# Layer 2 of a graph network aggregated by target chunks, with the work on finished tiles between its pieces

## The diff under test

Layer 2's aggregate goes chunk by chunk of targets instead of source tile by source tile, in two banks for each chunk, and waits for the first chunk's sources pair by pair. Products, mix, norms, transposes and the last layer's products of the tiles of a finished chunk are put between pieces of the next chunk. The last layer's first pass begins when the first two pairs of unit rows are there; its first eight steps alternate with the work on the remaining tiles. PSUM banks are dealt out by tables. The fillers at these places are gone. The addition of the last bias moves from pass 0 to pass 1, ahead of the finish of pass 0, and the diagonal is removed tile by tile. Loops over the steps are unrolled on ScalarE and VectorE.

```diff
+        P2_BANK = (6, 7, 6, 7, 6, 7)
+        TH_BANK = (0, 1, 4, 5, 4, 5)
+        P3_BANK = (0, 1, 3, 4, 3, 4)
+        TN_BANK = (3, 2, 5, 3, 5, 3)
+
+        def pair(r):
+
+            return range(2 * r, min(2 * r + 2, T))
+
+        def pair_cols(a, r):
+
+            k = len(pair(r))
+            return fm(a)[:, :, 2 * r * P:(2 * r + k) * P]
+
+        def pair_bank(bank, r):
+
+            return ps[:, bank, 0:F * 2 * P].rearrange("p (f n) -> p f n", f=F)[:, :, 0:len(pair(r)) * P]
...
             norm_apply(2, split=True)
-            copy_aggregate(agg_done, 2, ga)
-
-            norm_apply(3)
-            act.wait_ge(tr_copied, 4 * TR)
-            for t in range(T):
-                act.wait_ge(hn_mm, t + 1)
-                act.activation(l3_tile(t), ps[:, t % 4, 0:D], ACT.Copy).then_inc(hn_copied, 1)
-            for r in range(TR):
-                act.wait_ge(tr_done, 4 * TR + r + 1)
-                k = min(2, T - 2 * r)
-                act.activation(fm(h_hi)[:, :, 2 * r * P:(2 * r + k) * P],
-                               ps[:, 6 + r % 2, 0:F * 2 * P].rearrange("p (f n) -> p f n", f=F)[:, :, 0:k * P],
-                               ACT.Copy).then_inc(hi_done, 1)
-            for p in range(len(PASSES)):
+
+            def copy_agg2(c):
+
+                act.wait_ge(agg2_done, c + 1)
+                act.activation(part(ga, 0, c), ps[:, 2 * c, 0:CH[c][1]], ACT.Copy).then_inc(agg2_act, 1)
+
+            def copy_product3(r):
+
+                act.wait_ge(p3_mm, r + 1)
+                for t in pair(r):
+                    u = t - 2 * r
+                    act.activation(l3_tile(t), ps[:, P3_BANK[r], u * D:(u + 1) * D], ACT.Copy).then_inc(hn_copied, 1)
+
+            def high_part(r):
+
+                act.wait_ge(tn_mm, r + 1)
+                act.activation(pair_cols(h_hi, r), pair_bank(TN_BANK[r], r), ACT.Copy).then_inc(hi_done, 1)
+
+            def sim_exps(p, j0, j1):
+
                 w = pass_cols(p)[1]
-                with act.Fori(0, T) as j:
-                    if p == 0:
-                        act.wait_ge(tile_used, B3)
-                    else:
-                        act.wait_ge(tile_used, B3 + (p - 1) * T + j + 1)
+                for j in range(j0, j1):
+                    act.wait_ge(tile_used, B3 if p == 0 else B3 + (p - 1) * T + j + 1)
                     act.wait_ge(sim_mm, p * T + j + 1)
-                    act.activation(ring[:, ds(j * SW, w)], psf[:, ds((6 + (j + p) % 2) * 512, w)],
+                    act.activation(ring[:, j * SW:j * SW + w], ps[:, 6 + (p * T + j) % 2, 0:w],
                                    ACT.Exp).then_inc(sim_exp, 1)
+
+            copy_agg2(0)
+            norm_apply(3, groups=(0,))
+            copy_agg2(1)
+            copy_product3(0)
+            copy_product3(1)
+            norm_apply(3, groups=(1,))
+            copy_agg2(2)
+            high_part(0)
+            high_part(1)
+            copy_product3(2)
+            copy_product3(3)
+            sim_exps(0, 0, 2)
+            norm_apply(3, groups=(2,))
+            sim_exps(0, 2, 4)
+            high_part(2)
+            high_part(3)
+            sim_exps(0, 4, 7)
+            copy_product3(4)
+            copy_product3(5)
+            sim_exps(0, 7, 8)
+            high_part(4)
+            high_part(5)
+            sim_exps(0, 8, T)
+            for p in range(1, len(PASSES)):
+                sim_exps(p, 0, T)
...
-                if r >= 4:
-                    low_part(1, r - 4)
+                if r >= 3:
+                    low_part(1, r - 3)
                 dve.wait_ge(tr_copied, 2 * TR + r + 1)
                 round_stats(2, r)
-            for r in range(2, TR):
+            for r in range(3, TR):
                 low_part(1, r)
-            copy_aggregate(agg_done, 2, ga)
...
+            def copy_agg2(c):
+
+                dve.wait_ge(agg2_done, c + 1)
+                dve.tensor_copy(part(ga, 1, c), ps[:, 2 * c + 1, 0:CH[c][1]]).then_inc(agg2_dve, 1)
+
+            def mix(r):
+
+                dve.wait_ge(p2_mm, r + 1)
+                e = e_pair[r % 2]
+                for t in pair(r):
+                    u = t - 2 * r
+                    last = dve.scalar_tensor_tensor(e[:, u * D:(u + 1) * D], ps[:, P2_BANK[r], u * D:(u + 1) * D],
+                                                    dinv[:, t:t + 1], rowv[:, R_L2B:R_L2B + D], ALU.mult, ALU.add)
+                last.then_inc(p2_read, 1)
+                dve.wait_ge(p2_read, r + 1)
+                a, k = 2 * r * D, len(pair(r)) * D
+                link(dve.scalar_tensor_tensor(x[:, a:a + k], e[:, 0:k], 0.0, x[:, a:a + k], ALU.max, ALU.add))
+                round_stats(3, r)
...
+            copy_agg2(0)
+            mix(0)
+            mix(1)
+            copy_agg2(1)
+            copy_transposed(0)
+            copy_transposed(1)
+            mix(2)
+            mix(3)
+            square_norms(0)
+            square_norms(1)
+            norm_floor(0)
+            unit_rows(0)
+            copy_agg2(2)
+            rest(0)
+            rest(1)
+            copy_transposed(2)
+            copy_transposed(3)
+            mix(4)
+            mix(5)
+            square_norms(2)
+            square_norms(3)
+            norm_floor(1)
+            dve.wait_ge(diag_added, T)
+            on_diagonal(ndeg1, diag_removed, 0, 4)
+            edge_weights(0, 0, 1)
+            unit_rows(1)
+            edge_weights(0, 1, 3)
+            rest(2)
+            rest(3)
+            edge_weights(0, 3, 4)
+            copy_transposed(4)
+            copy_transposed(5)
+            on_diagonal(ndeg1, diag_removed, 4, 8)
+            edge_weights(0, 4, 6)
+            square_norms(4)
+            square_norms(5)
+            norm_floor(2)
+            on_diagonal(ndeg1, diag_removed, 8, T)
+            edge_weights(0, 6, 7)
+            unit_rows(2)
+            edge_weights(0, 7, 8)
+            rest(4)
+            rest(5)
+            edge_weights(0, 8, T)
+            for p in range(1, len(PASSES)):
                 edge_weights(p, 0, 5)
-                if p:
-                    finish_pass(p - 1)
-                else:
+                if p == 1:
+                    dve.wait_ge(h_done, 4 * T)
                     dve.tensor_tensor(x[:, :].rearrange("p (t d) -> p t d", d=D),
                                       x[:, :].rearrange("p (t d) -> p t d", d=D),
                                       rowv[:, R_L3B:R_L3B + D].unsqueeze(1).to_broadcast([P, T, D]), ALU.add)\
                        .then_inc(bias_done, 1)
+                finish_pass(p - 1)
                 edge_weights(p, 5, T)
             finish_pass(len(PASSES) - 1)
...
-            pe.wait_ge(tr_copied, 3 * TR)
-            keep_clock(8, 7)
             pe.wait_ge(diag_added, T)
-            aggregate(2)
-            pe.wait_ge(agg_copied, 6)
-            node_products(ga, W_L2, T)
-            keep_clock(10, 7)
-
-
-            to_feature_major(3, h, h_done, 3 * T)
-            pe.wait_ge(tr_copied, 4 * TR)
-            for t in range(T):
-                if t >= 4:
-                    pe.wait_ge(hn_copied, t - 3)
-                node_product(ps[:, t % 4, 0:D], ht, t, lambda f: weight(W_L3, f), D).then_inc(hn_mm, 1)
-            to_feature_major(4, ga, hn_done, 0)
-            pe.wait_ge(tr_copied, 5 * TR)
+
+            def aggregate2(c, j0, j1):
+
+                a, n = CH[c]
+                for j in range(j0, j1):
+                    if c == 0 and j % 2 == 0:
+                        pe.wait_ge(h16_done, TR + j // 2 + 1)
+                    for f in range(F):
+                        for half in (h_hi, h_lo):
+                            last = pe.matmul(ps[:, 2 * c + f, 0:n], half[:, j * D + f * P:j * D + (f + 1) * P],
+                                             at[:, j * W + a:j * W + a + n], start=j == 0 and half is h_hi,
+                                             stop=j == T - 1 and half is h_lo)
+                if j1 == T:
+                    last.then_inc(agg2_done, 1)
+
+            def product2(r):
+
+                c = 2 * r // 4
+                pe.wait_ge(agg2_act, c + 1)
+                pe.wait_ge(agg2_dve, c + 1)
+                if r >= 2:
+                    pe.wait_ge(p2_read, r - 1)
+                for t in pair(r):
+                    u = t - 2 * r
+                    last = node_product(ps[:, P2_BANK[r], u * D:(u + 1) * D], ga, t, lambda f: weight(W_L2, f), D)
+                last.then_inc(p2_mm, 1)
+
+            def pair_transposes(bank, src, r):
+
+                for f in range(F):
+                    for t in pair(r):
+                        a, u = t * D + f * P, t - 2 * r
+                        last = pe.transpose(ps[:, bank, f * 2 * P + u * P:f * 2 * P + (u + 1) * P],
+                                            src[:, a:a + P], ident[:, :])
+                return last
+
+            def transpose_h(r):
+
+                pe.wait_ge(h_done, 3 * T + min(2 * r + 2, T))
+                if r == 2:
```

(164 more changed lines are left out.)

## The computation

```python
h = jnp.maximum(_layernorm(x, axis=-1), 0.0)        # layer 2
dinv = jax.lax.rsqrt(node_degree)
a_norm = dinv * (adj + eye) * dinv
x = x + jax.nn.relu((a_norm @ h + h) @ W2 + b2)

h = jnp.maximum(_layernorm(x, axis=-1), 0.0)        # last layer
h = h @ weight
h_norm = h / jnp.maximum(norm(h, axis=1), 1e-8)
sim = h_norm @ h_norm.T
attn = softmax(sim + jnp.log(adj + 1e-8), axis=1)
x = x + attn @ h + bias
```

## The kernel as it stood

| quantity | us |
|---|---|
| time, median of 3 (lowest, highest) | 593.91 (591.34, 594.24) |
| the profiled execution: time, span | 594.84, 593.1 |
| span 426.7 to 452.3 (aggregate): TensorE busy | 25.54 of 25.60 |
| span 452.3 to 463.5 (products with W2): TensorE busy | 9.60 of 11.20 |
| span 463.5 to 483.0: TensorE busy, fillers among it | 17.07 of 19.50 |
| span 508 to 593: TensorE busy | 79.58 of 85.00 |
| whole span: TensorE, VectorE, ScalarE, GpSimd busy | 513.2, 383.7, 285.1, 147.8 |

### One profiled run, no edit

One profiled execution on the slowest core, in us unless ns is written; L12 is line 12 of the kernel. 1 busy time (PEld: TensorE's weight loads), 2 busy tenths in 40 slices (PEclk: granted clock), 3 DMA queues, 4 the chain that ended last, 5 costly groups with the idle time before them and its releaser, 6 DMA issues.

```text
span 593.1 us, 8191 instructions
## 1 busy us (share of the span) xinstructions
PE 513.2 (87%) x2255; PEld 310.8 (52%) x2255; DVE 383.7 (65%) x634; ACT 285.1 (48%) x332; POOL 147.8 (25%) x130
## 2 busy tenths in 40 slices
PE   1789399888868999999998899995798898999996
PEld 1445265435833444454455343355555885777784
DVE  4899749963946686878758863668602957442433
ACT  5461133201449999999557897361600332212121
POOL 5578819990211223141100000001200210000000
PEclk9989699998897999999999999998699999999998
DMA  8920000000004712481160678500000000000001
GB/s 308 404 71 0 0 0 1 0 1 0 1 1 181 292 54 82 168 344 51 47 235 0 228 258 300 199 1 0 1 0 1 1 1 0 1 1 27 28 0 42
DMA packets 15653, 49.41 MB, mean 83 GB/s; under 512 B 2370, under 2 KB 7436, under 8 KB 15628
## 3 DMA queue, kind: packets, MB, share of 16 engines
q1 hardware_dynamic: 15628, 49.09, 22.3%
HBM read 29.64 MB, written 19.44 MB: 83 GB/s over the span
## 4 chain that ended last, share of the span: by engine, by line
PE 55%; DVE 22%; issue 7%; ACT 3%; POOL 3%; DMA 2%; ACTq 1%; DVEq 1%; POOLq 0%; SPq 0%
PE ps L1388 13%; PE ps L1554 9%; PE ps L1482 7%; PE ps L1542 6%; PE ps L1178 5%; PE ps L1218 4%; PE ps L1246 4%; DVE sb_ring L748 4%; DVE sb_tt L741 3%; PE ps L1186 2%; DVE sb_stats L639 2%; POOL sb_shared L380 2%; DVE sb_ga L976 1%; DVE sb_bnst L903 1%; PE ps L1367 1%
## 5 line engine op out<-in xcount | busy, mean ns | idle before, releaser
L748 DVE TENSOR_TENSOR sb_ring<-sb_ring,sb_adj_t (+1 forms) x55 | 110.6, 2030 | 31.6 <-ACT sb_ring L503 25.9
L1388 PE MATMUL ps<-sb_ring,sb_vs 128*128 (+2 forms) x264 | 104.6, 554 | 10.3 <-DVE sb_ring L748 5.5
L1388 PEld LDWEIGHTS ps<-sb_ring,sb_vs 128*128 128x128 f32 x264 | 50.1, 193 | 62.9 <-issue 57.5
L495 ACT ACTIVATE sb_tt<-sb_frow,sb_f (+1 forms) x44 | 62.0, 1410 | 0.7 <-DVE sb_f L845 0.7
L503 ACT ACTIVATE sb_ring<-sb_tt (+1 forms) x44 | 58.1, 1319 | 5.8 <-issue 4.4
L1554 PE MATMUL ps<-sb_shared,sb_ring 128*128 128x257 f32 (+1 forms) x242 | 59.8, 382 | 1.0 <-DVE sb_ring L1113 1.0
L1113 DVE SCALAR_TENSOR_TENSOR sb_ring<-sb_adj_t,sb_epsv,sb_ring x44 | 25.2, 572 | 53.2 <-ACT sb_ring L618 52.5
L1246 PE MATMUL ps<-sb_ring,sb_vs 128*128 (+1 forms) x132 | 53.2, 561 | 4.5 <-POOL sb_vs L374 4.5
L417 POOL COPY sb_vs<-sb_h x44 | 29.1, 661 | 103.4 <-PE ps L1388 101.9
L618 ACT ACTIVATE sb_ring<-ps x44 | 19.9, 453 | 71.1 <-PE ps L1542 71.1
L1482 PE MATMUL ps<-sb_shared,sb_h 128*64 128x512 f32 x132 | 52.4, 552 | 1.7 <-DMA sb_shared<-spill 1.4
(11 more groups left out here) (178 smaller groups left out, 713.2 us busy)
## 6 DMA issues: line engine op xcount, KB each, us to landing
spill<-sb_ring SPq DMA_DIRECT2D x26, 678.0 KB, 3.1
sb_shared<-spill SPq DMA_DIRECT2D x22, 678.0 KB, 4.8
sb_ring<-in_adj_t SPq DMA_DIRECT2D x4, 678.0 KB, 8.4
sb_ring<-spill SPq DMA_DIRECT2D x4, 678.0 KB, 6.3
sb_tt<-in_adj_t SPq DMA_DIRECT2D x3, 678.0 KB, 12.7
sb_wt<-in_mats SPq DMA_DIRECT2D x6, 256.0 KB, 11.0
sb_rinv<-in_adj_t SPq DMA_DIRECT2D x2, 678.0 KB, 15.6
sb_gb<-in_adj_t SPq DMA_DIRECT2D x2, 678.0 KB, 18.1
```

The source lines that it names most:

```text
L495: act.activation(tt[:, ds((m % 3) * W, W)], frow[:, ds(head_of(m) * W, W)], ACT.Tanh, bias=f2[:, ds(head_of(m) * T + node_of(m), 1)], scal ...
L748: dve.tensor_tensor(w, w, at[:, ds(j * W, W)], ALU.mult).then_inc(tile_masked, 1)
L1388: last = pe.matmul(ps[:, b * NC + c, 0:w], vs[:, (b * 2 + par) * P:(b * 2 + par + 1) * P], ring[:, ds(((BE + n) % RING) * W + a, w)], star ...
```

## Expected

TensorE was taken to set the end, with savings only ahead of the last layer's steady steps. 593.9 us less 20 (16 fillers and waits, 4 early start) plus 5 (3 waits, 1 clock, 1 bias) gave 579 us, range 572 to 588.

## On the chip

The kernel now needs 3.3% less time.

The kernel after takes 573.90 us (median of 4 runs, 570.90 to 575.23), the kernel before beside it 592.94 us (591.34 to 594.24). The ratio is 0.9673, 95% interval 0.9625 to 0.9721: 19.0 us less. The profiled pair differs by a little more: spans of 593.1 and 571.7 us. Beside the last two experiments two of the 13 executions of the kernel before took 1079.68 and 1360.88 us, a slow state that the ratios leave out; its median there is 593.06 us with them and 592.19 us without.

A forecast was written before the change was run, and what follows sets the result against it.

The forecast's parts named there:

- Its mechanism: Aggregate to last layer: one tile group's chain runs under another group's aggregate or similarities, so most of 16.0 us goes.
- Fillers and waits between the aggregate and the last layer's products: Aggregate's end to first product with values: 16.0 of 47.1 us are fillers and chain waits, most of which goes.
- Early start: Layer 2's aggregate begins on the first source pair, about 419 instead of 426.8 us; at half clock, 4 us counted.
- Waits in the new order: VectorE's single queue makes TensorE wait about 3 us, mainly for first edge weights and around the last group.
- Clock lost behind a gap: TensorE in this stage: a gap of 2 us halves the clock for some us; 1 us allowed.
- The moved bias addition: Beside a pass's finish: the 3.08 us addition and that finish exceed the lead of two steps, costing 1 us.
- The rival case: Aggregate and products: without fillers TensorE starves at half clock, 20 us gained against 25 or more lost; slower: chance 0.04.

The follow-up runs named there:

- the last two experiments: Kernel after with both interleavings undone, 595.49 us; kernel after with its aggregate again waiting for the last residual tile and sixteen fillers, 579.34 us.

## Afterwards

### Why the prediction was right

The prediction was 579 us, with 572 to 588 as its range; 573.90 us was measured, inside and near the low end. The kernel before took 592.94 us beside it, so 19.0 us were gained where 15 were forecast. Its mechanism was right; of the terms of its sum the largest was 4 us too small, and the smaller ones were off by up to 1.6 us, most of them in the same direction.

The main cause of the gain is that TensorE no longer waits, or fills its waits, for the chain that turns aggregated tiles into unit rows (copy, mix, statistics, power, normalisation, transposes, norm). Between the aggregate's start and the ninth step of the last layer's first pass it spent 13.8 us on fillers (98 matmuls) and stood idle 6.8 us before (90.86 - 84.04); after, it does no filler and is idle 3.7 us (77.82 - 74.08). With both interleavings taken out (the pieces of work between the aggregate's chunks, and the last layer's first steps between the work on the remaining tiles), and early start, chunks, PSUM tables and unrolled loops kept, the kernel took 595.49 us instead of 573.90, the whole gain and more. Each hides a stretch of its own: with the whole aggregate run before any product it took 584.70 us, with the last layer begun only after all transposes 582.73 us (there up to 1.6 us are due to the order chosen on VectorE). The Trainium skill, page "Perfetto Trace Analysis", section "Optimization Strategy", says that performance may be improved by interleaving the stretches of a kernel in which different engines are the most contended. Here VectorE was busy for 0.11 us of the aggregate's 25.60 and for 13.81 of 19.50 us in a stretch behind it, and these runs agree, with 10.8 us and at least 7.2 us (8.8 - 1.6) for the two.

Point by point:

- **Fillers and waits between the aggregate and the last layer's products, put at 16.0 us.** This is the term that was mis-sized: it is 20.1 us. Both rounds of transposes had been allowed 4.2 us each, the busy time of their rows. That busy time holds overlap and half clock; at full clock a transpose starts 0.11 us behind the one before (four in 0.44 us), so twice 22 need 4.8 us and not 8.4. With 3.0 for the first three similarities and 2 x 9.6 for the products (by starts, not by busy times that overlap), of the 47.1 us from the aggregate's end to the first product with the values 47.1 - 19.2 - 4.8 - 3.0 = 20.1 us remain.
- **Early start, put at 4 us.** The aggregate began 8.65 us earlier. Because its first 6 us ran at 1.2 GHz, the 56 matmuls ahead of the first product with W2 took 15.15 us (433.99 - 418.13 - 0.71) where they took 12.09 when begun late, 3.1 us more; 5.6 us are left, 4.9 after 0.7 us of waiting for the fp16 low part of a pair of sources. Of the 8.65 us, 1.4 come from VectorE making the first low part one round sooner (418.13 us against 419.52 with the early start alone in the kernel before). They bring little: the early start makes the first product with W2 come 5.7 us sooner in the kernel after (433.99 against 439.67) and 5.6 us sooner in the kernel before (448.35 against 453.90). The runs gave 4.6 us for it alone in the kernel before, 589.72 against 594.34, and 5.4 us in the kernel after, 579.34 against 573.90.
- **Waits in the new order, put at 3 us.** They are 3.7 us: 0.7 in the first chunk, 1.8 for edge weights, 1.2 for the high part of the last group's unit rows, the last two where the prediction had put them.
- **Clock lost behind a gap, put at 1 us.** None: the granted clock is 1.00 in every window from 424 to 496 us. The longest wait there is 1.24 us.
- **The moved bias addition, put at 1 us.** One wait of 0.54 us in pass 1, where 3.08 us of bias and the finish of pass 0 stand between two edge weights.

In sum 5.6 + 20.1 - 3.7 - 0.5 = 21.5 us, against 21.4 between the two spans; the medians give 19.0, with an interval of 16.5 to 22.2 us. The prediction had 4 + 16 - 5 = 15.

The rival case, TensorE starved at half clock without fillers and near 600 us, did not come, but the runs show that it is real: in the kernel before, with the early start, the fillers' removal cost 3.1 us (592.78 against 589.72; some 1.2 of it arose ahead of this stage), and behind gaps of 3 to 5 us the same groups of matmuls took nearly twice their time (5.07 instead of 2.75 us for twelve matmuls of the products with W3 in the kernel with both interleavings undone). In the kernel after it stayed away: no wait from the aggregate's start on is longer than 1.24 us, and from 424 to 496 us the clock stays at 1.00. Its price was also put inconsistently: 35 us of work at half clock would cost 35 us more, not 25, and would end near 609 us.

### What to carry to other kernels

Fillers count as busy time, so count the matmuls whose result is read and take the rest of a stage as what reordering can win. Where a chain over several engines stands behind a stage that finishes all its outputs at once, let the stage finish them in chunks and run one chunk's chain under the next chunk's matmuls, and go on into the following stage: each of the two was worth about as much as the other here, and neither replaced the other. Take matmul prices from the distance between starts in a stretch at full clock, since busy times of rows overlap and hide half clock.

### What the hardware showed that was not expected

A gap can cost TensorE well more than its length, and more than the 1 us that was allowed for it. In the kernel with the whole aggregate first, a wait of 4.69 us was followed by 2.9 us of loss to half clock; the kernel with both interleavings undone had a granted clock of 0.66 over 15 us in which it was busy for 9. Nor need the fall show while TensorE is idle: with the last layer begun late the clock was still 1.00 in the 2 us in which TensorE did nothing (468 to 470 us), and 0.50 from 472 to 474, when it was busy again. It can show there, though: in the kernel before with early start and no fillers it was already 0.50 in an idle stretch (466 to 468 us), behind an earlier wait of 3.31 us. The windows with the last layer begun late:

```profile
468.00:470.00 2.00, 0.00 (x0) 1.00 0.00 0
470.00:472.00 2.00, 0.18 (x1) 0.97 0.00 0
472.00:474.00 2.00, 2.00 (x11) 0.50 0.00 0
```
